# Two-layer graph convolution: twelve instead of nine of a chunk's fifteen edge slots split into high and low parts, in another order, with a shorter last chunk

**Profile.** One profiled execution on the slowest core, in us unless ns is written; L12 is line 12 of the kernel. 1 busy time (PEld: TensorE's weight loads), 2 busy tenths in 40 slices (PEclk: granted clock), 3 DMA queues, 4 the chain that ended last, 5 costly groups with the idle time before them and its releaser, 6 DMA issues.

```text
span 2630.0 us, 34087 instructions
## 1 busy us (share of the span) xinstructions
PE 2186.5 (83%) x6636; PEld 1139.8 (43%) x6636; DVE 1360.2 (52%) x3387; ACT 1325.5 (50%) x2677; POOL 1521.3 (58%) x1624
## 2 busy tenths in 40 slices
PE   7625888888888888888895698888888888898888
PEld 7612444444444444444442344444444444444444
DVE  8813565555555655655563444444444444444444
ACT  6713555555555555555552454444445555544444
POOL 0046666666666666666644666666666666666663
PEclk9997999999998999899997898999999999989999
DMA  9487666666666666666654666666776666666664
GB/s 214 101 237 224 198 196 196 195 196 198 191 195 203 200 197 197 197 196 195 197 161 151 193 206 207 208 209 207 214 215 203 211 211 210 208 209 206 209 211 125
DMA packets 190030, 519.31 MB, mean 197 GB/s; under 512 B 48922, under 2 KB 49047, under 8 KB 187501
## 3 DMA queue, kind: packets, MB, share of 16 engines
q0 software_dynamic: 128064, 416.97, 53.4%
q1 hardware_dynamic: 57798, 101.57, 12.9%
q10 hardware_dynamic: 4138, 0.46, 0.1%
HBM read 478.26 MB, written 40.61 MB: 197 GB/s over the span
## 4 chain that ended last, share of the span: by engine, by line
another core or an unknown queue 30%; ACT 19%; PE 17%; issue 15%; DVE 12%; ACTq 5%; POOL 1%; DVEq 1%; DMA 0%; POOLq 0%; SPq 0%
ACT high L493 9%; ACT ps L491 7%; PE ps L897 6%; PE ps L989 4%; DVE low L774 4%; DVE hots L767 4%; PE ps L904 2%; PE ps L986 2%; PE ps L984 2%; ACT arena L500 1%; ACTq L492 1%; DVE ps L793 1%; DVE stats L796 1%; PE ps L892 1%
## 5 line engine op out<-in xcount | busy, mean ns | idle before, releaser
L372 POOL DMA_INDIRECT arena<-table,idx_now x1590 | 1505.7, 947 | 921.2 <-issue 491.5
L774 DVE TENSOR_TENSOR low<-arena,ps 128x512 fp32r<-128x512 f32 x954 | 641.9, 684 | 273.3 <-issue 151.6
L984 PE MATMUL ps<-high,hots 128*128 128x512 f32 x954 | 569.1, 596 | 164.4 <-issue 101.1
L989 PE MATMUL ps<-arena,hots 128*128 128x512 f32 x1272 | 694.1, 658 | 0.0
L493 ACT CAST high<-arena 128x512 fp32r<-128x512 f32 x954 | 589.8, 618 | 45.8 <-issue 33.5
L491 ACT CAST ps<-arena 128x512 fp32r<-128x512 f32 x954 | 562.0, 589 | 85.1 <-issue 55.0
L516 ACT COPY work<-ps 128x512 f32<-128x512 f32 x106 | 62.1, 586 | 927.0 <-remote 892.3
L986 PE MATMUL ps<-low,hots 128*128 128x512 f32 x954 | 421.0, 441 | 31.0 <-issue 21.8
L767 DVE TENSOR_SCALAR hots<-iota_f,loc_now 128x128 fp32r<-128x128 f32 x1590 | 351.4, 292 | 3.7
L984 PEld LDWEIGHTS ps<-high,hots 128*128 128x128 f32 x954 | 195.4, 205 | 358.6 <-issue 259.2
L989 PEld LDWEIGHTS ps<-arena,hots 128*128 128x128 f32 x1272 | 249.5, 211 | 162.0 <-issue 149.1
(11 more groups left out here) (104 smaller groups left out, 1062.8 us busy)
## 6 DMA issues: line engine op xcount, KB each, us to landing
arena<-table SPq DMA_DIRECT2D x106, 256.0 KB
arena<-table,idx_now POOLq DMA_INDIRECT x1590
arena<-in_x_dram SPq DMA_DIRECT2D x53, 256.0 KB
table<-arena SPq DMA_DIRECT2D x52, 256.0 KB
out_dram<-arena SPq DMA_DIRECT2D x52, 256.0 KB
arena<-in_x_dram SPq DMA_DIRECT2D x10, 1120.0 KB
table<-arena SPq DMA_DIRECT2D x10, 1120.0 KB
w<-in_L_gnn_W_dram SPq DMA_DIRECT2D x2, 1024.0 KB, 12.1
```

Source lines behind the costliest of these rows:

```text
L372: nc.gpsimd.indirect_dma_start(out=rows[u][:, c, :], out_offset=None, in_=table[L][:, :], in_offset=bass.IndirectOffsetOnAxis(ap=idx_now[: ...
L774: nc.vector.tensor_tensor(low[a % NBUF], rows[u][:, c, :], high_ps[a % NB][:, :], ALU.subtract).then_inc(s_low, 1)
L984: nc.tensor.matmul(tx_ps[u][:, :], hot, high[a % NBUF], start=c == 0, stop=False)
L989: last = nc.tensor.matmul(tx_ps[u][:, :], hot.bitcast(F32), rows[u][:, c, :], start=c == 0, stop=c == SLOTS - 1)
```

**Starting point.**

- median of three runs: 2633.4 us (2630.42 to 2634.17)
- the profiled execution's own time: 2631.7 us
- its span: 2630.0 us
- mean granted TensorE clock: 0.923 of full
- TensorE busy: 2186.5 us (83%)
- VectorE busy: 1360.2 us (52%)
- ScalarE busy: 1325.5 us (50%)
- GpSimd busy: 1521.3 us (58%)
- DMA, mean over the span: 197 GB/s

**Computes.**

```python
norm = -dinv[src] * dinv[dst]                     # dinv = 1 / sqrt(degree)
def conv(h, W0, W1, b):                           # h [6250, 512], W [512, 512]
    tx1 = segment_sum(h[src] * norm[:, None], dst, num_segments=6250)
    return h @ W0 + tx1 @ W1 + b
h = maximum(layernorm(x), 0)
h = conv(h, W1_0, W1_1, b1)
h = layer_norm(h, gamma, beta)
h = where(h >= 0, h, 0.01 * h)
out = x + conv(h, W2_0, W2_1, b2)
```

**Change tried.** Slots 4, 8 and 12 are split too, so that only slots 5, 11 and 13 go through a full fp32 matmul. The high and low parts still have nine buffers each: parts 9, 10 and 11 (slots 10, 12 and 14) use the buffers of parts 0, 1 and 2 again. ScalarE and VectorE now make the first four parts of a chunk in a row before anything else; the copy of the own rows moves from behind the second part to behind the sixth. Chunks start 1900 instead of 1892 edges apart, and the last chunk has 11 instead of 15 slots and does its own matmul after its sum is closed.

```diff
-    STRIDE = 1892
+    STRIDE = 1900
+    SLOTS_LAST = 11
+    CAP_LAST = SLOTS_LAST * P
-    LAST = 110
+    LAST = 80
-    SPLIT = (0, 1, 2, 3, 6, 7, 9, 10, 14)
+    SPLIT = (0, 1, 2, 3, 4, 6, 7, 8, 9, 10, 12, 14)
     NS = len(SPLIT)
     NBUF = 9
     NB = 3
+    SPLIT_LAST = tuple(c for c in SPLIT if c < SLOTS_LAST)
...
+        def slots_of(i):
+            return SLOTS_LAST if is_last(i) else SLOTS
+
+        def slot_no(L, i):
+            return L * ((NC - 1) * SLOTS + SLOTS_LAST) + i * SLOTS
 
         def last_use(L, i, a):
             if a >= NBUF:
-                return (L * NC + i + 2) * SLOTS + SPLIT[a - NBUF] + 1
+                return slot_no(L, i) + 2 * SLOTS + SPLIT[a - NBUF] + 1
+            if L == 1 and isinstance(i, int) and i == 0:
+                return slot_no(1, 0) + 2 * SLOTS
             before = max(b for b in range(NS) if b % NBUF == a)
-            return (L * NC + i + 1) * SLOTS + SPLIT[before] + 1
+            return slot_no(L, i) + SLOTS + SPLIT[before] + 1
...
                 def act_step(i, u, h):
-                    highs(0, 2)
-                    copy_own(L, i, u)
+                    highs(0, 4)
                     if L == 0 and at_least(i, 2):
                         take_std(i - 2)
-                    highs(2, 4)
+                    highs(4, 5)
                     if L == 0 and at_least(i, 2):
                         make_sloped(i - 2, u)
-                    highs(4, 6)
+                    highs(5, 6)
+                    copy_own(L, i, u)
                     if at_least(i, 1):
...
                         take_tx(L, i - 1, 1 - u)
...
                 def dve_step(i, u, h):
-                    lows(0, 2)
+                    lows(0, 4)
                     if at_least(i, 2):
                         if L == 0:
                             epi = conv_stats(i - 2, u)
                         else:
                             finish2(i - 2, u, h - 1)
-                    lows(2, 3)
+                    lows(4, 5)
                     if L == 0 and at_least(i, 2):
                         norm1(i - 2, u, epi)
-                    lows(3, 4)
+                    lows(5, 6)
                     if L == 0 and at_least(i, 2):
                         finish1(i - 2, u)
-                    lows(4, 6)
                     if more:
                         copy_loc(L, i + 1, 1 - u)
...
                 def step(i, u, h):
...
                     slots(i, u, h, 11, 14)
-                    dense_own(L, i, u)
+                    if not is_last(i):
+                        dense_own(L, i, u)
                     slots(i, u, h, 14, SLOTS)
                     close(L, i, u)
+                    if is_last(i):
+                        dense_own(L, i, u)
```

More of the change, by code:

```diff
@@ L72, in gnn_kernel @@
     assert HC % 2 == 0 and NT % 2 == 0 and NC % 2 == 1 and NS % NB == 0 and SLOTS % GW == 0
-    assert (NC - 2) * STRIDE + CAP < E and (NC - 1) * STRIDE + CAP >= E and STATIC * (NC - 2) + P >= N - LAST
+    assert (NC - 2) * STRIDE + CAP < E and E - CAP_LAST < (NC - 2) * STRIDE + CAP and STATIC * (NC - 2) + P >= N - LAST
     for node in range(N):
@@ L117, in gnn_kernel @@
         part_f = sb("part_f", [P, 1])
-        idx_all = sb("idx_all", [P, NC * SLOTS], I32)
-        loc_all = sb("loc_all", [P, NC * SLOTS])
+        idx_all = sb("idx_all", [P, (NC - 1) * SLOTS + SLOTS_LAST], I32)
+        loc_all = sb("loc_all", [P, (NC - 1) * SLOTS + SLOTS_LAST])
         idx_now = sb("idx_now", [P, 2, SLOTS], I32)
@@ L227, in split_no, with is_last, use_no @@
         def split_no(L, i, c):
-            return (L * NC + i) * NS + SPLIT.index(c)
+            return L * ((NC - 1) * NS + len(SPLIT_LAST)) + i * NS + SPLIT.index(c)
+        def is_last(i):
+            return isinstance(i, int) and i == NC - 1
+        def slots_of(i):
+            return SLOTS_LAST if is_last(i) else SLOTS
+        def slot_no(L, i):
+            return L * ((NC - 1) * SLOTS + SLOTS_LAST) + i * SLOTS
         def last_use(L, i, a):
             if a >= NBUF:
-                return (L * NC + i + 2) * SLOTS + SPLIT[a - NBUF] + 1
+                return slot_no(L, i) + 2 * SLOTS + SPLIT[a - NBUF] + 1
+            if L == 1 and isinstance(i, int) and i == 0:
+                return slot_no(1, 0) + 2 * SLOTS
             before = max(b for b in range(NS) if b % NBUF == a)
-            return (L * NC + i + 1) * SLOTS + SPLIT[before] + 1
+            return slot_no(L, i) + SLOTS + SPLIT[before] + 1
         def scale(i, n):
             return scal[:, bass.ds(i * 4 + n, 1)]
-        def use_no(L, u, h):
-            return L * ((NC + 1) // 2 if u == 0 else NC // 2) + h
+        def use_no(L, u, h, c=0):
+            return L * ((NC + 1) // 2 - (c >= SLOTS_LAST) if u == 0 else NC // 2) + h
         def hot_of(u, c):
@@ L285, in edge_slots @@
                              bass.AP(array.tensor, 0, [[SLOTS, P], [STRIDE, NC - 1], [1, SLOTS]])).then_inc(s, 16)
-                sp.dma_start(target[:, (NC - 1) * SLOTS:NC * SLOTS],
-                             array[E - CAP:E].rearrange("(p c) -> p c", c=SLOTS)).then_inc(s, 16)
+                sp.dma_start(target[:, (NC - 1) * SLOTS:(NC - 1) * SLOTS + SLOTS_LAST],
+                             array[E - CAP_LAST:E].rearrange("(p c) -> p c", c=SLOTS_LAST)).then_inc(s, 16)
             edge_slots(dst, dst_slots, s_dsts)
@@ L366, in gather_chunk @@
                 pool.wait_ge(s_idxc, n + 1)
-                for c in range(SLOTS):
+                for c in range(slots_of(i)):
                     if c % GW == 0:
-                        pool.wait_ge(s_slot, n * SLOTS + c + GW)
+                        pool.wait_ge(s_slot, slot_no(L, i) + c + GW)
                         pool.sem_inc(s_pass, 1)
@@ L417, in _ @@
                 act.dma_start(edge_i[0:1, 0, NC - 2:NC - 1],
-                              dst[E - CAP - 1:E - CAP].rearrange("(k c) -> k c", c=1)).then_inc(s_edges, 16)
+                              dst[E - CAP_LAST - 1:E - CAP_LAST].rearrange("(k c) -> k c", c=1)).then_inc(s_edges, 16)
                 act.dma_start(edge_i[0:1, 1, 0:NC - 2],
@@ L480, in copy_idx @@
             def copy_idx(L, i, u):
-                nc.scalar.copy(idx_now[:, u, :], idx_all[:, bass.ds(i * SLOTS, SLOTS)]).then_inc(s_idxc, 1)
+                nc.scalar.copy(idx_now[:, u, 0:slots_of(i)], idx_all[:, bass.ds(i * SLOTS, slots_of(i))]).then_inc(s_idxc, 1)
             def make_high(L, i, u, h, which):
@@ L486, in make_high @@
                     s = split_no(L, i, c)
-                    act.wait_ge(s_gath[u][c], 16 * (use_no(L, u, h) + 1))
-                    if not isinstance(s, int) or s >= NB:
+                    act.wait_ge(s_gath[u][c], 16 * (use_no(L, u, h, c) + 1))
+                    if L == 1 and isinstance(i, int) and i == 0 and a < NB:
+                        act.wait_ge(s_low, split_no(1, 0, SPLIT[0]))
+                    elif not isinstance(s, int) or s >= NB:
                         act.wait_ge(s_low, s - NB + 1)
@@ L531, in highs @@
                     def highs(a0, a1):
-                        make_high(L, i, u, h, SPLIT[a0:a1])
-                    highs(0, 2)
-                    copy_own(L, i, u)
+                        make_high(L, i, u, h, (SPLIT_LAST if is_last(i) else SPLIT)[a0:a1])
+                    highs(0, 4)
                     if L == 0 and at_least(i, 2):
                         take_std(i - 2)
-                    highs(2, 4)
+                    highs(4, 5)
                     if L == 0 and at_least(i, 2):
                         make_sloped(i - 2, u)
-                    highs(4, 6)
+                    highs(5, 6)
+                    copy_own(L, i, u)
                     if at_least(i, 1):
@@ L575, in _ @@
                 for c in range(SLOTS):
-                    act.wait_ge(s_gath[u][c], 16 * use_no(1, u, 0))
+                    act.wait_ge(s_gath[u][c], 16 * use_no(1, u, 0, c))
             layer(1)
@@ L747, in _ @@
             post.settle(dve)
-            loc_chunks = loc_all[:, :].rearrange("p (i c) -> p i c", c=SLOTS)
-            nc.vector.tensor_tensor(loc_chunks, loc_chunks, base_f[:, :].unsqueeze(2).to_broadcast([P, NC, SLOTS]),
-                                    ALU.subtract).then_inc(s_loc, 1)
+            loc_chunks = loc_all[:, 0:(NC - 1) * SLOTS].rearrange("p (i c) -> p i c", c=SLOTS)
+            post.add(nc.vector.tensor_tensor(loc_chunks, loc_chunks, base_f[:, 0:NC - 1].unsqueeze(2).to_broadcast(
+                [P, NC - 1, SLOTS]), ALU.subtract))
+            post.settle(dve)
+            nc.vector.tensor_scalar(loc_all[:, (NC - 1) * SLOTS:], loc_all[:, (NC - 1) * SLOTS:], float(BASE_MAX),
+                                    None, ALU.subtract).then_inc(s_loc, 1)
             dve.wait_ge(s_loc, 1)
@@ L757, in copy_loc @@
                 if isinstance(i, int) and i == 0:
-                    dve.wait_ge(s_slot, (L * NC + 2) * SLOTS)
+                    dve.wait_ge(s_slot, slot_no(L, 0) + 2 * SLOTS)
                 else:
```

(22 more changed lines are left out.)

**Estimate beforehand.** The prediction took a loop of ScalarE and VectorE preparing parts for a waiting TensorE as the bound: 2633 us + 60 (layer 0's head) - 15 (layer 1) - 5 (last chunk), about 2673, said as 2675 us, range 2525 to 2770.

**After the run.** New time over old: 1.1824, so slower.

The changed kernel takes 3116.75 us (median of eight runs, 3112.0 to 3120.03) against 2634.36 us of the kernel before, measured beside it: 1.1824 times as long, 95% interval 1.1811 to 1.1838. The direction was forecast, the size was not: 482 us more, where some 40 were expected.

What follows compares the result with a forecast made beforehand.

Steps and rivals of the forecast that it cites:

- A loop of ScalarE, VectorE and TensorE sets the length, around the head of the chunk: Whole chunk, about 22.5 us: ScalarE and VectorE prepare parts, TensorE waits at the head, then runs with hardly a gap.
- TensorE gets back 1.3 us a chunk, 0.85 of it behind the transposes: Three newly split slots save TensorE 1.3 us a chunk; about 0.85 us, slots 8 and 12, lies in the gapless stretch.
- the price of a split slot against a full one: On TensorE, a full fp32 slot costs 0.9 us, a split slot's two passes 0.46 us.
- TensorE was also said to work for 17 to 19 us of a chunk: TensorE's work in a chunk of about 22.5 us, put at some 17 to 19 us, with no engine full.
- The head of a chunk in layer 0 grows by 2.0 us: Layer 0, statistics now after slot 3's low part: transposes 2.0 us later; less 0.85, about 1.1 us a chunk, 60 us lost.
- the forecast's 9.3: Layer 0, from the end of slot 14 to the transposes: about 9.3 us counted, against 7.3 before the change.
- In layer 1 the longer head and the shorter tail nearly cancel, or give 15 us: Layer 1, which has no statistics: longer head and shorter tail nearly balance, or save 15 us.
- The shorter last chunk gives 5 us: At the last chunk, made shorter by the change: some 5 us saved.
- the path that was to make it slower: Layer 0's longer head, with statistics and more parts ahead of the sum's scaling: 60 us lost; slower given chance 0.60.

**Why the prediction got the side right and the size wrong.**

The main cause: the kernel's chunk is a loop through GpSimd, and the three more split slots made ScalarE's copy of the row numbers, which GpSimd needs for its next 15 gathers, come so late that GpSimd stood for it: 8.9 us a chunk, where it had stood 4.1 us for another reason, in both layers alike. With the count of split slots changed alone, in the old order, the kernel took 3119 us; with everything else of the change and nine split slots it took 2607 us, where the kernel before took 2625 us. With twelve split slots and the copy of the row numbers moved to the start of ScalarE's chunk it took 2787 us (1.0618 times the kernel before, the changed kernel 1.1824 times), so two thirds of the loss hang on when this copy is made.

The chunk adds up so. From the start of GpSimd's first gather to the end of its fifteenth it is 15 x 0.947 + 14 x 0.30 = 18.4 us. In the changed kernel ScalarE has meanwhile come to its copy of the transposed sum and waits there; TensorE's signal for the transposes reaches it 3.2 us after the last gather issue has ended (2224.79 to 2227.98). From there ScalarE makes four high parts, at 1.04 us each, and then copies the row numbers; GpSimd's next gather starts 5.7 us after ScalarE's wait ended (2200.59 to 2206.33 in the chunk ahead). 18.4 + 3.2 + 5.7 is 27.3 us, and the chunk is 27.1 to 27.5 us. In the kernel before, one high part stood between the two copies, and the numbers were there 1.5 us before the first gather that used them (889.42 to 890.90 in layer 0); from copy to gather 0.9 us is enough. GpSimd stood only for a slot's late signal, ahead of its sixth gather: 18.4 + 4.1 = 22.5 us, for a chunk of 22.5 us. So moving the numbers up in the kernel before changed nothing (1.0003).

Three more slots of 1.04 us, 3.1 us, are more than there was to spare in layer 0 (1.5 - 0.9, 0.6 us) and nearly all of it in layer 1 (4.2 - 0.9, 3.3 us). Once GpSimd stops for the numbers, its stream begins earlier in TensorE's chunk, and a signal that was in time is late: in the chunks read of the kernel before the transposes of the sum end 8.6 us into the stream in layer 0 and some 5 us in layer 1, and in layer 0 their signal came within 0.01 us; in the changed kernel they end 13.6 us into it (2206.33 to 2219.96) and the signal comes 8.0 us late. How the one leads to the other is read from these numbers; no run separates the two, least of all in layer 1.

Step by step:

- A loop of ScalarE, VectorE and TensorE sets the length, around the head of the chunk: wrong, and this is the step that failed. GpSimd, busy for 58% of the span, does not appear in it. But its 18.4 us of issue plus the 4.1 us in which it stood were the 22.5 us of the chunk, and its idle time was the number to explain. What lies between a wait that ends and the copy that frees GpSimd was not counted: each split slot put there costs 1.04 us a chunk, and the longer way now also falls behind the signals that come late.
- TensorE gets back 1.3 us a chunk, 0.85 of it behind the transposes: the price of a split slot against a full one (0.46 against 0.9 us) was read rightly from the trace, but the saving never reached the time. (TensorE was also said to work for 17 to 19 us of a chunk; the busy rows give 19.7, 526.79 us in 600.) Its busy time rose by 20 us, at a granted clock that fell from 0.92 to 0.84 with the longer idle time.
- The head of a chunk in layer 0 grows by 2.0 us, through the statistics and the six parts ahead of the sum's scaling: right in size. From the matmul that closes a chunk's sum to the transposes in the next chunk it was 7.7 us before and 9.6 us in the changed kernel, 1.9 more (the forecast's 9.3 counted from a point some 0.4 us later). But it was hidden: the chunk of the changed kernel is as long in layer 1, which has no statistics, as in layer 0 (27.5 and 27.1 us). Only with the row numbers copied early do the layers part: layer 1 is back at 22.6 us a chunk and layer 0 stays at 25.4. Of these 2.9 us the head would account for 1.9 if it counted whole; the granted clock, 0.83 in layer 0 against 0.92 before, may hold part of the rest. Neither was tried apart.
- In layer 1 the longer head and the shorter tail nearly cancel, or give 15 us: wrong in the result, 5 us a chunk were lost there as well, by the row numbers. No row stood behind the 15 us.
- The shorter last chunk gives 5 us: with nine split slots it and the other order give about 18 us together, by one run; the 5 us were not tried apart.

That the time came out slower, as forecast with a chance of 0.60, was luck: the path that was to make it slower cost nothing that can be seen in the changed kernel, and another one, which the forecast did not have, cost more than ten times the forecast loss.

That late signals are part of it is shown from the other side. With a wait added to GpSimd, for its tenth gather to land before the eleventh is issued, the changed kernel took 2898 us instead of 3117 (1.1041 instead of 1.1824 times the kernel before): in the pause TensorE's signals came, 2.1 us after the tenth issue had ended, and ScalarE went on earlier.

What stays open is why TensorE's signals are held. They are not held by the bytes in flight: with gathers of half the size the kernel took 3109 us (1.1845 times the kernel before), though the DMA engines moved 100 instead of 172 GB/s. Nor does the landing of the last gather free them: with half the size its last packet ended 1.5 instead of 2.5 us after the issue, and the signals came 3.1 us after it as before; with the added wait they came before the last packet. What goes with them is the end of GpSimd's unbroken issuing; why some 3 us pass from there to the signals was not found.

**What to carry to other kernels.**

Before pricing work on the busiest engine, follow the engine that feeds the loop, even at 58% busy: add up its work per chunk and its idle time per chunk, find what ends the idle time, and count everything that another engine does ahead of that release. A small copy that lets the next loads start belongs ahead of optional work in its engine's program; here its place was worth some 320 us with twelve split slots and nothing with nine. When a wait ends long after the releaser's record, compare it with the moment at which other engines' waits end: several ending together point to a common holder, not to the work in between.

**What the runs showed of the hardware.**

TensorE's semaphore signals can arrive late while GpSimd issues indirect gathers without a break. In the chunks read of either kernel a signal 8.6 us into a stream of gathers, one each 1.25 us, still arrived within 0.01 us of the matmul's end; most of those later in the stream did not (in the changed kernel 8.0 us late for the transposes, in the kernel before 6.7 us for a slot and 6.4 us for a product), and they arrived in order, many 0.04 us apart, beginning 3.0 to 3.2 us after the last issue had ended. In all 22 stops of GpSimd between 1800 and 2400 us of the changed kernel ScalarE's wait for them ended 3.0 to 3.3 us after that issue, and with gathers of half the bytes 2.9 to 3.3 us after, although the data had then landed 1 us sooner. A pause after ten gathers lets them through as well, 2.1 us after the tenth issue in the chunk read. Signals of VectorE and ScalarE recorded in the same stretch came within 0.02 us (ended at 2221.51 and 2219.18, arrived at 2221.52 and 2219.19).
